# Attention and a six-layer windowed stack on one core: shared memory for stacks and weights, a divided set-up, and the window mask written in tiles of the scores

## The chip, the cores and the metric

The kernel runs on one core of a Trainium2 chip, with five engines: PE (TensorE, matmuls), DVE (VectorE), ACT (ScalarE), POOL (GpSimd) and SP (SyncE, which issues the DMAs). Each engine has its own program; they meet at semaphores. The metric is the device time of one execution in microseconds (us).

## The reference

The input x has 4 sequences of 1024 tokens of 128 features. It is layer-normed, and two branches run on the result; their outputs are added to x.

```
def _L0_attn_ref(x, W_qkv, q_scale, k_scale, W_out):     # 16 heads of 8
    qkv = jnp.einsum('bsd,de->bse', x, W_qkv)
    q, k, v = jnp.split(qkv, 3, axis=-1)
    q = _layernorm(q, q_scale)
    k = _layernorm(k, k_scale)
    ...
    scores = jnp.where(future[None, None, :, :], jnp.finfo(scores.dtype).min, scores)
    attn = jax.nn.softmax(scores, axis=-1)
    ...
def local_attention(q, k, v):                            # 16 heads of 64, windows of 32 tokens
    ...
    bk2, bv2 = (look(bk), look(bv))                      # the window before, then the own one: 64 keys
    ...
    mask = (it < jb) | (it > jb + w) | (jb == -1)
    sim = jnp.einsum('bhwie,bhwje->bhwij', bq, bk2) * QK_SCALE
    sim = jnp.where(mask, -jnp.finfo(sim.dtype).max, sim)
    attn = jax.nn.softmax(sim, -1)
...
for i in range(DEPTH):                                   # 6 layers
    x = attn_layer(shift_tokens(x), Wqkv[i], q_scale[i], k_scale[i], Wo[i]) + x
    x = ffn_layer(shift_tokens(x), ln_g[i], ln_b[i], W1[i], b1[i], W2[i], b2[i]) + x
...
xn = _layernorm(x, axis=-1)
x = x + _L0_attn_ref(xn, ...) + _L0_ffn_ref(xn, ...)
```

## The kernel before

**Preparation** (`prepare`). x is loaded into `xtok` as 32 chunks of 128 tokens, normalised on DVE (`bn_stats`, line 119, then the rest) and turned on PE into `xa`, the transposed input of the layers, and `xb`, that of attention.

**Attention set-up** (the `pre` block of `attention`). q, k and v of 32 chunks are projected; DVE takes means and variances of q and k. Then come 16 turns of 512 columns, alternately q and k: DVE normalises four chunks (line 276), PE turns them into a bank of PSUM (line 252), ACT scales the bank into `full` (line 306) and casts it into a first bf16 part (308), DVE subtracts that part from `full` into `rest` (284), ACT casts the second part (312), POOL subtracts for the third (332), and SP stores the three parts to DRAM (223). There are four slots of `full`, `rest` and `parts`. From DRAM the parts are loaded again (line 189) as stacks, `q_stack` and `k_stack`, for each of four head groups. At the end of the block SP waits for all stores; every engine passes a barrier.

**Attention steps.** 16 steps (4 sequences x 4 head groups) of row maxima, scores (line 506), exponentials on ACT (598), a causal selection on POOL (638) and values on PE (523: 32 columns of weights, 512 f32 columns streamed). `wide_full` counts the blocks of scores that PE has finished, `NS` = 38 in a step. The stacks of a head group are last read in the fourth sequence, those of groups 0 to 2 before those of group 3.

**Set-up of the layers** (`windowed`, a block of its own). SP loads the rope table and the mask; ACT casts the identity and four copies of the mask to bf16 (854, 856); DVE clears some tensors. After a barrier SP issues layer 0's weights and scales (976 to 1002), and the main block begins.

**The layers.** 96 pairs of 128-token chunks (u = 0 and 1; 16 pairs in a layer). Each engine runs its own `body(pair)`, a list written out by hand in which each call works on a pair of a certain lag; pairs 0 to 5 and the last six are unrolled, the rest is a loop. PE's list begins with `scores(pair - 3, 0)`, behind the last projection of the list before, and has `scores(pair - 3, 1)` in its middle. PSUM banks are taken from a ring of 8 in a fixed order of uses (`USES`); `bank_free` makes an engine wait for the last reader of the bank's earlier use: for the first chunk's scores `gated0` and `gated1`, the products of the feed-forward gate on DVE (line 1686), for the second chunk's `k_added`, the rope sums of k (line 1610). `hold` puts values to wait for into registers. `scores` writes the mask into the two banks of scores, as a product of the identity and `mask_bf` (line 1106), and then adds 128 products of 64 x 32 tiles (line 1118), one for each head and window. For the first chunk the mask's copy is chosen by `r % PAIRS_B`, in a register: the first window of a sequence has no window before it.

## Time and profile before

| | us |
|---|---|
| median of 3 runs | 3897.81 (3894.65 to 3899.23) |
| profiled execution, its own time | 3900.27 |
| its span | 3898.5 |
| PE busy in the span | 3697.8 (95%) |
| DVE, POOL, ACT busy | 3220.9 (83%), 3065.0 (79%), 2893.9 (74%) |
| mean granted clock | 0.98 |

The span is what the trace covers; the profiled execution's own time is 1.8 us longer. Busy time counts an engine's instructions, not its waits; a mean over the span mixes stages, so the rows below are taken from single stages.

### The profile page before, as it was taken

The numbers are of one execution on the slowest core, as the hardware profiler recorded it, in microseconds if no ns is written. First come the engines' busy times: TensorE is split into PE (matmuls) and PEld (weight loads), VectorE is DVE, ScalarE is ACT, GpSimd is POOL, SyncE is SP. The second block draws the span as 40 slices with busy tenths as digits, with TensorE's granted clock in tenths as the row PEclk, the third lists the DMA queues.
The fourth block names the chain that finished last, engine by engine and source line by source line (L and its number), as shares of the span: only waits on it lengthen the run. The fifth ranks groups of instructions, "written<-read, shape, count | busy, mean of one in ns | idle before, by whom it ended". The sixth has DMA issues, their size and how long they took to land. (4 is left out here: it accounts for less than half of the span.)

```text
span 3898.5 us, 173964 instructions
## 1 busy us (share of the span) xinstructions
PE 3697.8 (95%) x65792; PEld 2516.8 (65%) x65792; DVE 3220.9 (83%) x6438; ACT 2893.9 (74%) x5873; POOL 3065.0 (79%) x3927
## 2 busy tenths in 40 slices
PE   4899997899999999999999999999999999999997
PEld 2344443577777777777777777777777777777775
DVE  7787884788888888888888888888888888888885
ACT  5466665677777777777777777777777777777774
POOL 4211111889999999999999999999999999999993
PEclk7799998999999999999999999999999999999998
DMA  2422211222222322223222232222232222222222
GB/s 78 75 38 38 38 26 34 80 67 65 65 65 70 87 63 63 64 63 91 64 64 65 65 85 72 65 65 65 65 91 62 64 63 63 74 64 65 65 66 56
DMA packets 176134, 250.64 MB, mean 64 GB/s; under 512 B 46726, under 2 KB 65796, under 8 KB 175108
## 3 DMA queue, kind: packets, MB, share of 16 engines
q1 hardware_dynamic: 176004, 248.94, 26.1%
q8 instruction: 77, 1.26, 0.1%
q14 instruction: 53, 0.43, 0.0%
HBM read 39.08 MB, written 8.39 MB: 12 GB/s over the span
## 5 line engine op out<-in xcount | busy, mean ns | idle before, releaser
L1075 PE MATMUL w_ring<-w_wqkv,w_xs 128*128 (+1 forms) x2304 | 1155.5, 604 | 23.3 <-DMA w_scales<-in_L_ffn_k_scale 19.1
L1466 POOL TENSOR_TENSOR w_qr<-w_raw,w_tc 128x512 f32<-128x512 f32 x384 | 490.4, 1277 | 163.9 <-PE w_ring L1095 157.3
L1480 POOL TENSOR_TENSOR w_qr<-w_qr,w_qrot 128x512 f32<-128x512 f32 x384 | 573.1, 1492 | 0.0
L1075 PEld LDWEIGHTS w_ring<-w_wqkv,w_xs 128*128 128x128 f32 x2304 | 378.2, 191 | 189.3 <-issue 161.1
L1473 POOL TENSOR_TENSOR w_qrot<-w_raw,w_tc 128x512 f32<-128x512 f32 x384 | 486.3, 1278 | 0.0
L1151 PEld LDWEIGHTS w_ring<-w_pts,w_vw 64*64 64x64 f32 x24576 | 378.4, 135 | 96.2 <-issue 96.2
L669 DVE TENSOR_REDUCE a_row_max<-a_ring 128x1 f32<-128x512 f32 (+3 forms) x608 | 361.4, 655 | 87.1 <-PE a_ring L485 62.3
L1266 ACT ACTIVATE w_ksq<-w_ring 128x512 f32<-128x512 f32 x384 | 229.5, 598 | 273.1 <-PE w_ring L1075 273.1
L598 ACT ACTIVATE a_probs<-a_wide 128x512 f32<-128x512 f32 (+1 forms) x608 | 313.8, 582 | 157.3 <-PE a_wide L506 154.7
L638 POOL TENSOR_SCALAR_AFFINE_SELECT a_probs<-a_probs 128x512 f32<-128x512 f32 x128 | 81.6, 638 | 437.2 <-ACT a_probs L598 437.2
L1151 PE MATMUL w_ring<-w_pts,w_vw 64*64 64x32 f32 x24576 | 400.1, 220 | 7.1 <-issue 5.5
L1488 POOL TENSOR_TENSOR w_qr<-w_qr,w_rn 128x512 f32<-128x512 f32 x384 | 398.0, 1047 | 0.0
L1496 POOL TENSOR_TENSOR w_kr<-w_kr,w_rn 128x512 f32<-128x512 f32 x384 | 397.3, 1046 | 0.0
L1165 PEld LDWEIGHTS w_ring<-w_ot,w_wo 128*128 128x128 f32 x3072 | 365.1, 192 | 47.6 <-issue 42.9
L1165 PE MATMUL w_ring<-w_ot,w_wo 128*128 128x128 f32 x3072 | 374.5, 275 | 1.6 <-ACT w_ot L1352 1.2
L1610 DVE TENSOR_TENSOR w_kr<-w_ring,w_turn 128x512 f32<-128x512 f32 x384 | 264.3, 688 | 132.5 <-PE w_ring L1085 132.3
L1595 DVE TENSOR_TENSOR w_turn<-w_ring,w_tc 128x512 f32<-128x512 f32 x384 | 264.7, 689 | 130.5 <-ACT w_ksq L1266 105.2
L1642 DVE TENSOR_TENSOR w_p<-w_p,w_rinv 128x512 f32<-128x512 f32 x384 | 310.1, 827 | 3.0
L1118 PEld LDWEIGHTS w_ring<-w_kt,w_qt 64*32 64x32 f32 x24576 | 254.0, 105 | 88.6 <-issue 88.5
L1345 ACT COPY w_pts<-w_ring 128x512 f32<-128x512 f32 x384 | 215.1, 586 | 127.4 <-PE w_ring L1130 127.3
L1273 ACT ACTIVATE w_qsq<-w_ring 128x512 f32<-128x512 f32 x384 | 230.8, 601 | 101.5 <-PE w_ring L1075 100.4
L1616 DVE TENSOR_REDUCE w_mx<-w_ring 128x8 f32<-128x512 f32 x384 | 247.5, 686 | 58.7 <-PE w_ring L1118 48.3
(158 smaller groups left out, 8649.8 us busy)
## 6 DMA issues: line engine op xcount, KB each, us to landing
w_vw<-w_v SPq DMA_DIRECT2D x1152, 128.0 KB, 2.3
w_vw<-w_v SPq DMA_DIRECT2D x768, 64.0 KB, 2.0
a_q_stack<-q_parts SPq DMA_DIRECT2D x144, 64.0 KB
a_k_stack<-k_parts SPq DMA_DIRECT2D x144, 64.0 KB
w_wqkv<-in_L_ffn_Wqkv SPq DMA_DIRECT2D x6, 1536.0 KB, 6.0
q_parts<-ap_parts SPq DMA_DIRECT2D x8, 384.0 KB, 3.5
k_parts<-ap_parts SPq DMA_DIRECT2D x8, 384.0 KB, 3.4
w_wo<-in_L_ffn_Wo SPq DMA_DIRECT2D x12, 256.0 KB, 3.2
```

The source lines that it names most:

```text
L598: nc.scalar.activation(probs[kc % 2][:, h0:h0 + heads, lo:hi], src, ACT.Exp).then_inc(exp_done, 1)
L669: nc.vector.tensor_reduce(dst, src, AX.X, ALU.max).then_inc(r_done, 1)
L1075: nc.tensor.matmul(bank(what, i, u)[:], xs[u][:], rhs, start=True, stop=True).then_inc(done, 1)
L1151: mm = nc.tensor.matmul(out[HD * e:HD * (e + 1), P * n + BAND * w:P * n + BAND * (w + 1)], vw[u][keys, w, at:at + HD], pts[e][keys, n, BAN ...
L1165: mm = nc.tensor.matmul(bank("wo", 0, u)[:, 0:P], wo[:, n, :], ot[n // 4][:, (n % 4) * P:(n % 4 + 1) * P], start=(n == 0), stop=(n == 7))
L1466: nc.gpsimd.tensor_tensor(by_head(qr[i][:]), by_head(raw[i][:]), wide(table(u, Q_COS)), ALU.mult).then_inc(q_straight[i], 1)
L1473: nc.gpsimd.tensor_tensor(halves(qrot[i][:]), swapped(raw[i][:]), split_table(u, Q_SIN), ALU.mult).then_inc(q_rotated[i], 1)
L1480: nc.gpsimd.tensor_tensor(qr[i][:], qr[i][:], qrot[i][:], ALU.add).then_inc(q_added[i], 1)
L1488: nc.gpsimd.tensor_tensor(by_head(qr[i][:]), by_head(qr[i][:]), factor, ALU.mult).then_inc(q_normal[i], 1)
L1496: nc.gpsimd.tensor_tensor(by_head(kr[i][:]), by_head(kr[i][:]), factor, ALU.mult).then_inc(k_normal[i], 1)
L1595: nc.vector.tensor_tensor(halves(turn[i][:]), swapped(bank("k", i, u)[:]), split_table(u, K_SIN), ALU.mult).then_inc(k_turned_half[i], 1)
L1642: nc.vector.tensor_tensor(p[u][e][:], p[u][e][:], per_head(rinv[:, 8 * e:8 * e + 8]), ALU.mult).then_inc(divided[e], 1)
```

## The change

1. `prepare`: x is loaded by four DMAs with a semaphore each; ident has its own semaphore, for which PE and SP wait.
2. The set-up turns: DVE normalises one chunk of four, ACT three, with a new tensor `shift` (minus mean times rstd); ACT reads the bank straight into the first part and `full` is gone; DVE forms the remainder from the bank; `parts` has 8 slots, `rest` 3; SP's loads of the first stacks stand behind other turns.
3. SP's wait for the stores stands at the head of the attention block.
4. One tensor, `shared`, holds the stacks of head groups 0 to 2 and later the layers' weights, rope table and masks (class `Loads`). SP issues layer 0's loads at the end of the attention block, behind waits on `wide_full`. The block that sets up the layers loads nothing; its ACT prepares the mask's tensors.
5. The mask: eight matmuls of 64 x 32 tiles, one for each window and bank, of a selection `sel` with `mask_bf`; for the first window of the first chunk `sel_first`, which ACT writes once a pair (`choose_rows`).

```diff
+            for b in range(B):
+                some = slice(b * (S // P), (b + 1) * (S // P))
+                sp.dma_start(t.xtok[:, some, :], t.x[b].rearrange("(c p) d -> p c d", p=P)).then_inc(x_loaded[b], 16)
+            sp.dma_start(t.ident[:], t.ident_d).then_inc(ident_loaded, 16)
...
-                for n in range(SLOTS):
-                    sp.wait_ge(stored[n], 16 * (N_TURNS // SLOTS))
...
-                        for k in range(4):
+                        for k in range(1):
...
-                        nc.vector.tensor_tensor(rest[s][:], full[s][:], parts[s][:, 0, :], ALU.subtract).then_inc(rested, 1)
+                        nc.vector.scalar_tensor_tensor(rest[unit % RESTS][:], bank[unit % 4][:], cols[:, unit % 2:unit % 2 + 1],
+                                                       parts[unit % SLOTS][:, 0, :], ALU.mult, ALU.subtract).then_inc(rested, 1)
...
+                def normalise(n):
+                    for k in range(1, 4):
+                        c, w = 4 * (n // 2) + k, n % 2
+                        m = 2 * c + w
+                        nc.scalar.activation(qk[:, w, c, :], qk[:, w, c, :], ACT.Identity, bias=shift[:, m:m + 1],
+                                             scale=rstd[:, m:m + 1]).then_inc(act_normal, 1)
...
-                    nc.scalar.activation(full[s][:], bank[n % 4][:], ACT.Copy, scale=cols[:, n % 2:n % 2 + 1]).then_inc(scaled, 1)
-                    act.wait_ge(scaled, n + 1)
-                    nc.scalar.copy(parts[s][:, 0, :], full[s][:]).then_inc(parted, 1)
+                        act.wait_ge(stored[n % SLOTS], 16 * (n // SLOTS))
+                    nc.scalar.activation(parts[n % SLOTS][:, 0, :], bank[n % 4][:], ACT.Copy, scale=cols[:, n % 2:n % 2 + 1]).then_inc(parted, 1)
+                    if n + 2 < N_TURNS:
+                        normalise(n + 2)
...
         @block.sync
         def _(sp):
+            for n in range(SLOTS):
+                sp.wait_ge(stored[n], 16 * (N_TURNS // SLOTS))
...
+            sp.wait_ge(wide_full, NS * (STEPS - 2))
+            t.loads.load_wqkv(sp, 0, 0)
+            t.loads.load_consts(sp)
+            sp.wait_ge(wide_full, NS * (STEPS - 1))
+            t.loads.load_scales(sp, 0, 0)
+            t.loads.load_masks(sp)
+            t.loads.load_wo(sp, 0)
+            t.loads.load_ffn(sp, 0)
...
+                nc.scalar.copy(mask_bf[:].rearrange("p (j k) -> p j k", j=8), masks[:, MASK].unsqueeze(1).broadcast_to([P, 8, WIN]))
+                nc.scalar.copy(sel_both[:], masks[:, SEL])
+                nc.scalar.activation(sel[:], masks[:, SEL], ACT.Copy, scale=masks[:, ROWS + 1:ROWS + 2])
                 for n in range(PAIRS_B):
-                    nc.scalar.copy(mask_bf[:, n, :].rearrange("p (j k) -> p j k", j=8),
-                                   masks[:, min(n, 1), :].unsqueeze(1).broadcast_to([P, 8, WIN]))
+                    at = ROWS + min(n, 1)
+                    nc.scalar.copy(first[:, n:n + 1], masks[:, at:at + 1])
...
+                hold(pe, r + 1, *[bank_before("sc", e, u, r)[1] for e in range(2)])
+                fixed_wait(pe)
                 for e in range(2):
                     bank_free(pe, "sc", e, u, r)
-                slot = r % PAIRS_B if u == 0 else 1
-                for e in range(2):
-                    nc.tensor.matmul(bank("sc", e, u)[:], ident_bf[:], mask_bf[:, bass.ds(slot, 1), :].rearrange("p s n -> p (s n)"),
-                                     start=True, stop=False, skip_group_check=True)
+                if u == 0:
+                    wait(pe, sel_ready, r + 1)
+                for w in range(4):
+                    for e in range(2):
+                        d = slice(HD * e, HD * (e + 1))
+                        chosen = sel_first if u == 0 and w == 0 else sel
+                        nc.tensor.matmul(bank("sc", e, u)[BAND * w:BAND * (w + 1), :], chosen[d, :], mask_bf[d, :],
+                                         start=True, stop=False, skip_group_check=True)
...
+            def choose_rows(r):
...
+                chunk(act, scored, r, 0, back=2)
+                nc.scalar.activation(sel_first[:], sel_both[:], ACT.Copy, scale=first[:, bass.ds(r % PAIRS_B, 1)]).then_inc(sel_ready, 1)
```

On PE, in the loop's body, the first chunk's mask and scores stand behind a projection (`w_xs`). Before:

```order
L1075 MATMUL w_ring<-w_wqkv,w_xs 128x512 [waits w_k_added0,w_w_early,w_xs_ready]
L966 UNCONDITIONAL_BRANCH
L966 ISA
L1106 ISA [waits w_gated1,w_gated0]
L1106 MATMUL w_ring<-w_mask_bf,w_ident_bf 128x512 x2
L938 ISA
L1118 MATMUL w_ring<-w_kt,w_qt 32x64 [waits w_k_stored1,w_q_stored1,w_q_stored0,w_carried,w_k_stored0,w_consts]
L1118 MATMUL w_ring<-w_kt,w_qt 32x64 x63
```

After:

```order
L1135 MATMUL w_ring<-shared,w_xs 128x512 [waits w_k_added0,w_early,w_xs_ready]
L1056 UNCONDITIONAL_BRANCH
L1056 ISA
L1172 MATMUL w_ring<-w_mask_bf,w_sel_first 32x512 [waits w_gated1,w_sel_ready,w_gated0,consts]
L1172 MATMUL w_ring<-w_mask_bf,w_sel_first 32x512
L1172 MATMUL w_ring<-w_mask_bf,w_sel 32x512 x6
L1028 ISA
L1184 MATMUL w_ring<-w_kt,w_qt 32x64 [waits w_k_stored1,w_q_stored1,w_q_stored0,w_carried,w_k_stored0,consts]
```

The two wide matmuls have become eight small ones, of which the first two read `w_sel_first`; the instruction that forms an address (`L1106 ISA`) is gone, and the first small matmul waits for `w_sel_ready` and `consts` too. The second chunk's mask changes in the same way, without `w_sel_first`.

On ACT, the first set-up turns of attention (`ap_bank` is the PSUM bank of a turn). Before:

```order
L306 ACTIVATE ap_full<-ap_bank,a_cols 128x512 [waits ap_turned,ap_cols_ready]
L308 CAST ap_parts<-ap_full 128x512 [waits ap_scaled]
L306 ACTIVATE ap_full<-ap_bank,a_cols 128x512 [waits ap_turned]
L308 CAST ap_parts<-ap_full 128x512 [waits ap_scaled]
L312 CAST ap_parts<-ap_rest 128x512 [waits ap_rested]
```

After:

```order
L378 ACTIVATE ap_qk<-ap_qk,ap_shift,ap_rstd 128x128 [waits ap_shifts_ready,ap_cols_ready]
L378 ACTIVATE ap_qk<-ap_qk,ap_shift,ap_rstd 128x128 x5
L393 ACTIVATE ap_parts<-ap_bank,a_cols 128x512 [waits ap_turned]
L378 ACTIVATE ap_qk<-ap_qk,ap_shift,ap_rstd 128x128 x3
L393 ACTIVATE ap_parts<-ap_bank,a_cols 128x512 [waits ap_turned]
L378 ACTIVATE ap_qk<-ap_qk,ap_shift,ap_rstd 128x128 x3
L383 CAST ap_parts<-ap_rest 128x512 [waits ap_rested]
```

The scaling into `ap_full` and its cast have become one instruction from the bank, and three normalisations (`ap_qk`) stand in each turn.

On SP, at the end of attention and before the layers. Before:

```order
L162 UNCONDITIONAL_BRANCH [waits a_stacked2,a_stacked3,a_stacked1,a_stacked0]
L845 UNCONDITIONAL_BRANCH [waits barrier_Pool_Activation_PE_DVE_SP_release]
L847 DMA w_rope_tab<-const_rope_tab 128x2048
L848 DMA w_masks<-const_mask_tab 128x128
L842 UNCONDITIONAL_BRANCH [waits w_consts]
L973 UNCONDITIONAL_BRANCH [waits barrier_Pool_Activation_PE_DVE_SP_release]
L976 DMA w_wqkv<-in_L_ffn_Wqkv 128x3072
L983 DMA w_scales<-in_L_ffn_q_scale 128x64
```

After:

```order
L89 DMA shared<-in_L_ffn_Wqkv 128x3072 [waits a_stacked3,a_stacked2,a_wide_full,a_stacked1,a_stacked0]
L82 DMA shared<-const_rope_tab 128x2048
L98 DMA shared<-in_L_ffn_q_scale 128x64 [waits a_wide_full]
L98 DMA shared<-in_L_ffn_q_scale 128x32 x2
L98 DMA shared<-in_L_ffn_k_scale 128x64
L98 DMA shared<-in_L_ffn_k_scale 128x32 x2
L85 DMA shared<-const_mask_tab 128x98
L105 DMA shared<-in_L_ffn_Wo 128x4x128 x2
L109 DMA shared<-in_L_ffn_W 128x682
```

The loads of the first layer, these and ten smaller ones, stand ahead of the barrier that ends attention, behind waits on `a_wide_full`; behind the barrier follow the loads of the loop.

## Rows read from the trace of the kernel before

**Rows 1.** Windows: engine busy us (instructions), PE clock, DMA share, GB/s.
```profile
1988.00:2020.80 32.80, 32.38 (x643) 23.40 (x642) 28.14 (x56) 25.79 (x54) 30.74 (x40) 1.00 0.25 64
800.00:3780.00 2980.00, 2940.31 (x58274) 2124.77 (x58273) 2555.11 (x4995) 2341.72 (x4813) 2763.84 (x3542) 1.00 0.26 68
```

**Rows 2.** List of waits: engine and line, releaser, us, times, longest.
```profile
PE w_ring L1130 <- DVE w_p L1642: 28.3, 95, 1.3
```

**Rows 3.** DMA issues of the first 34 us: KB, us to landing.
```profile
xtok<-in_L_attn_x SPq DMA_DIRECT2D x1, 0.5 KB, 10.0
```

**Rows 4.** Timeline of preparation: start, us, engine, line, what [idle before].
```profile
11.25 6.29 DVE L119 BATCH_NORM_STATS2 pre_stats<-xtok 128x6 f32<-128x128 f32 x32 [11.25 <-DMA ident<-const_ident]
```

**Rows 5.** Timeline of the attention set-up, from projections to turns.
```profile
37.11 0.27 ACT L298 COPY a_v_all<-ap_bank 128x128 f32<-128x128 f32 x1
...
62.74 3.16 DVE L276 TENSOR_SCALAR ap_qk<-ap_qk,ap_mean_var,ap_rstd 128x128 f32<-128x128 f32 x12
...
74.74 2.06 DVE L276 TENSOR_SCALAR ap_qk<-ap_qk,ap_mean_var,ap_rstd 128x128 f32<-128x128 f32 x4
74.85 0.62 ACT L312 CAST ap_parts<-ap_rest 128x512 bf16<-128x512 f32 x1 [0.64 <-DVE ap_rest L284]
...
75.55 1.17 POOL L332 TENSOR_TENSOR ap_parts<-ap_rest,ap_parts 128x512 bf16<-128x512 f32 x1 [1.41 <-ACT ap_parts L312]
```

**Rows 6.** Timeline around the end of the attention set-up.
```profile
105.62 0.41 SPq L223 DMA_DIRECT2D k_parts<-ap_parts  x1
...
111.75 0.10 PEld L482 LDWEIGHTS a_ring<-a_k_stack,a_q_stack 96*128 96x128 bf16 x1 [10.90 <-issue]
```

**Rows 7.** Timeline between attention and the layers.
```profile
664.60 0.38 SPq L847 DMA_DIRECT2D w_rope_tab<-const_rope_tab  x1
...
669.67 0.30 ACT L854 CAST w_ident_bf<-ident 128x128 bf16<-128x128 f32 x1 [13.97 <-DMA w_masks<-const_mask_tab]
669.87 2.17 ACT L856 CAST w_mask_bf<-w_masks 128x512 bf16<-128x512 f32 x4
...
672.30 1.28 ACT L1444 ACT_TABLE_LOAD   x1 [0.26 <-PEq L842]
...
682.65 5.46 PE L1075 MATMUL w_ring<-w_wqkv,w_xs 128*128 128x512 f32 x6 [19.07 <-DMA w_scales<-in_L_ffn_k_scale]
...
684.86 0.43 SPq L1002 DMA_DIRECT2D w_vecs<-in_L_ffn_b  x1
```

**Rows 8.** Windows, line 598 alone (attention's exponentials).
```profile
112.00:628.50 516.50, 294.95 (x570) 0.97 0.26 36
```

**Rows 9.** Groups by form: busy us, mean ns | idle before.
```profile
L1106 PE MATMUL w_ring<-w_mask_bf,w_ident_bf 128*128 128x512 bf16 x204 | 61.6, 384 | 0.4 <-DVE w_hid L1686 0.4
```

**Rows 10.** Timeline of a pair, first chunk's mask and scores.
```profile
2020.46 0.48 DVE L1686 SCALAR_TENSOR_TENSOR w_hid<-w_ring,w_b,w_gl 128x256 f32<-128x256 f32 x1
...
2021.26 0.11 PEld L1106 LDWEIGHTS w_ring<-w_mask_bf,w_ident_bf 128*128 128x128 bf16 x2 [0.96 <-issue]
...
2021.79 1.10 PEld L1118 LDWEIGHTS w_ring<-w_kt,w_qt 64*32 64x32 f32 x104 [0.42 <-issue]
```

**Rows 11.** Same place, sequencer records: duration ns min/median/max, first and last start.
```profile
L1106 PEldq FUSED_REGOPS  x1: 112/112/112, 2021.1 to 2021.1; - x1
...
L58 PEldq EVENT_SEMAPHORE  x3: 51/51/51, 2021.4 to 2021.7; - x3
```

**Rows 12.** Timeline of the same pair, second chunk's mask and scores.
```profile
2005.69 0.11 PEld L1106 LDWEIGHTS w_ring<-w_mask_bf,w_ident_bf 128*128 128x128 bf16 x2 [0.18 <-DVE w_kr L1610]
2005.69 0.60 PE L1106 MATMUL w_ring<-w_mask_bf,w_ident_bf 128*128 128x512 bf16 x2
...
2006.22 1.32 PEld L1118 LDWEIGHTS w_ring<-w_kt,w_qt 64*32 64x32 f32 x128 [0.42 <-issue]
```

**Rows 13.** Timeline of attention, a block of values.
```profile
607.87 1.92 PE L523 MATMUL a_out<-a_probs,a_v_pad 128*32 128x512 f32 x16
...
607.87 0.16 PEld L523 LDWEIGHTS a_out<-a_probs,a_v_pad 128*32 128x32 f32 x8 [0.31 <-POOL a_probs L638]
```

More of the change, by code:

```diff
@@ L94, in prepare @@
         turned = [ctx.enter_context(nc.psum_tensor(f"pre_turned{i}", [P, 512], F32)) for i in range(2)]
-        x_loaded = ctx.enter_context(nc.semaphore("pre_x_loaded"))
+        x_loaded = [ctx.enter_context(nc.semaphore(f"pre_x_loaded{b}")) for b in range(B)]
+        ident_loaded = ctx.enter_context(nc.semaphore("pre_ident_loaded"))
         stats_done = ctx.enter_context(nc.semaphore("pre_stats_done"))
@@ L132, in _ @@
         def _(pe):
+            pe.wait_ge(ident_loaded, 16)
             for n in range(CHUNKS // 4):
@@ L179, in attention @@
         stacked = [sem(f"stacked{n}") for n in range(GROUPS)]
-        FIRST_BACK = 5
+        STORED_FIRST = 4
+        LOADS_AFTER = (5, 6, 7, 8, 9, 9, 10, 10, 11)
+        SLOTS = 8
+        stored = [sem(f"stored{n}") for n in range(SLOTS)]
         TWO_ONES = struct.unpack("<f", struct.pack("<I", 0x3F803F80))[0]
@@ L204, in attention @@
             half = psb("half", [P, 2 * CHUNKS])
-            SLOTS = 4
-            full = [psb(f"full{n}", [P, 512]) for n in range(SLOTS)]
+            shift = psb("shift", [P, 2 * CHUNKS])
+            RESTS = 3
             parts = [psb(f"parts{n}", [P, 3, 512], BF16) for n in range(SLOTS)]
-            rest = [psb(f"rest{n}", [P, 512]) for n in range(SLOTS)]
+            rest = [psb(f"rest{n}", [P, 512]) for n in range(RESTS)]
             bank = [pre.enter_context(nc.psum_tensor(f"ap_bank{n}", [P, 512], F32)) for n in range(4)]
@@ L813, in windowed @@
         ring = banks("ring", 8)
-        w_early, w_wo, w_ffn, consts = sem("w_early"), sem("w_wo"), sem("w_ffn"), sem("consts")
+        w_early, w_wo, w_ffn, consts = loads.early, loads.out, loads.ffn, loads.consts
         xs_ready = sem("xs_ready")
@@ L1418, in body @@
                 exps(pair - 2, 1, 1)
+                choose_rows(pair - 1)
                 build_xs(pair, 0)
@@ L1838, in shape_constants @@
     seen = (j >= i % BAND) & (j <= i % BAND + BAND)
-    seen_first = seen & ((i >= BAND) | (j >= BAND))
-    masks = np.stack([np.where(m, f(0.0), f(MASKED)) for m in (seen_first, seen)], 1).astype(f)
+    row = i % WIN
+    mask = np.where(row < BAND, np.where(seen, f(0.0), f(MASKED)), np.where(j < BAND, f(MASKED), f(0.0)))
+    rows = np.concatenate([np.ones((P, 1)), np.where(row < BAND, 1.0, 0.0)], 1)
+    masks = np.concatenate([mask, np.where(i % BAND == np.arange(BAND)[None, :], 1.0, 0.0), rows], 1).astype(f)
     later = np.where(np.arange(P)[None, :] > np.arange(P)[:, None], f(MASKED), f(0.0)).astype(f)
```

182 lines of the change are left out of this document (103 added, 79 removed).

## Prediction

> **What bounds the kernel now.** I read the busy share by stage first. Between 800 and 3780 us, PE works 2940 of 2980 us, and in one period of the pair loop (32.80 us) it works 32.38, with POOL at 30.74, DVE at 28.14 and ACT at 25.79 [rows 1]. So PE sets the loop, and POOL is some 2 us a pair behind it. The one wait of PE in the loop that the list of waits shows is short: 28.3 us in 95 pairs for the probabilities that DVE divides, 0.30 a pair [rows 2]. A tenth of a microsecond taken out of PE's list in a pair is therefore worth 96 x 0.1 = 10 us, as long as DVE's and POOL's work follows; what is taken off another engine is worth nothing there. The first 112 us and the change of stage at 664 to 683 us are different: there each engine waits in turn, and a piece of the chain is worth its own length, once.
>
> **The change, part by part.** The sum is made against the profiled run, 3900.27 us (span 3898.5); the median of the three runs shown is 2.46 lower, and I take that off at the end.
>
> *Preparation.* The first statistics start at 11.25, when x and ident have both landed (x, issued at 0.88, takes 10.0 us), and the 32 of them take 6.29, 0.197 each [rows 3, 4]. With four loads and a wait for each, the first three batches are done while the last lands. If the pieces land one after the other, the last 8 start at about 11 and end at 11 + 8 x 0.197 = 12.6 in place of 17.54: 5 us saved. Three more issues stand ahead of ident in SP's queue, but nothing needs ident before the normalised tiles. Bounds: if all pieces land together only the wait for ident is gained, 11.25 - 10.88 = 0.4; at best 5.5. I take 5, because ident, issued behind x, also landed behind it: the queue seems to be served in order.
>
> *Set-up turns.* DVE spends 2.06 us of a turn on four normalisations, beside the remainder of 512 columns; the first normalisations start at 62.74 and the last of 16 stores is issued at 105.62 [rows 5, 6]. After the change, DVE has one normalisation and one remainder, and ACT has three normalisations, the first part and the second part: ACT becomes the bound. Its list from 62.74 on: 0.26 for the new shift on DVE ahead, 48 normalisations and 32 copies of 512 columns. A copy of 512 is 0.62; a 128-column copy is 0.27 [rows 5]. 48 x 0.27 + 32 x 0.62 = 32.8, so ACT ends at 95.8; the last subtraction on POOL (1.17) and the issue bring the last store to about 97.7, against 105.62: 8 us saved. With ACT's instructions overlapping by 0.1 it would be 13, with every one 0.05 longer 4. I take 8.
>
> *The wait for the stores.* Attention's first weight load is at 111.75, 6.1 us after the last store was issued, since SP waited for all stores inside the set-up block [rows 6]. Now SP waits in the next block, so PE starts as soon as the issue (0.41) and a barrier (about 0.4; 672.04 to 672.30 in [rows 7] shows one of 0.26) are over: 6.1 - 0.8 = 5.3 saved, 2 if another engine ends late. Group 0's first batch, which PE needs first, has been loaded by then. Behind SP's wait stand the other loads of the stacks, which start no later after the stores than before.
>
> *Layer 0's loads.* Between 664.60 and 682.65 the chain is: rope table and mask are issued, ACT waits for the mask until 669.67, casts until 672.04, a barrier until 672.30, then SP issues the weights (the last small ones at 684.86), and PE's first projection waits for the scales until 682.65, 19.07 us [rows 7]. After the change, everything is loaded in attention's last steps: the counters on which SP waits are 532 and 570 blocks of scores, and ACT has finished 570 by 628.5 [rows 8], 36 us before the issue at 664.60; the whole train of issues takes 13 us, so it has landed. What stays is ACT's set-up: a cast of the mask (0.6), two small ones (0.25 each) and eight of a single column (about 0.2), 2.5 in all, from 664.6 to 667.1; barrier 0.26; table load 1.28; and xs, a copy of 128 columns like the cast of 0.30 [rows 7]: PE at about 669, or 13.6 us saved. Bounds 11 (the first steps of the loop wait for POOL's table instead) to 15 (the column casts overlap).
>
> *The mask.* Per pair, two chunks. Before, each has two matmuls 128x128 of 512 columns (0.384 each by itself [rows 9], 0.60 for the two, so 0.22 apart), then a change to tiles of 64x32 for 128 scores; after, eight matmuls of 64x32 tiles and 512 columns, then the scores in the same tiling. The first chunk: DVE's product ends at 2020.94, PE's sequencer forms the mask's address (112 ns at 2021.1), the mask's weights go in at 2021.26, three semaphore instructions follow at 2021.4 to 2021.7, and the scores start at 2021.79 [rows 10, 11]. That chain is the sequencer's; PE's own work does not show in it. The address is gone, a wait for the chosen rows takes its place in part, and the six more matmuls must be dispatched. The price of a dispatch: 128 weight loads and matmuls of the scores go in 1.32 [rows 12], or (1.32 - 0.10) / 64 = 19 ns a pair of row groups; six are 0.11. So the mask starts at about 2021.10, and the scores 0.53 + 0.11 later, at 2021.74: 0.06 saved. The second chunk: weights at 2005.69, scores at 2006.22, 0.53 for two matmuls 0.22 apart and about 0.09 in which the array changes its tiling [rows 12]. Eight tiles together cover the array once, so they stream in 0.22; then the sequencer's 0.35 plus 0.11 is later: 0.46 against 0.53, 0.07 saved. Together 0.13 a pair, 96 x 0.13 = 12 us. Both ends: nothing at all or -0.05 (an extra semaphore instruction behind the gate costs about 0.13, the spacing of those three), and 0.75 if the sequencer is ahead everywhere and only the streaming counts (scores at 2021.32 in place of 2021.79, and 0.25 behind the mask in place of 0.53: 0.47 + 0.28). ACT's selection of the rows, once a pair, is hidden: ACT is busy 25.79 of 32.80 [rows 1], and the rows are chosen many steps before the scores; without that cover it would cost 0.3 a pair.
>
> That eight tiles stream together is an inference. The nearest row: values of attention, tiles of 128x32, 16 matmuls of 512 f32 columns in 1.92 us, with eight weight loads within 0.16 while the first four stream [rows 13]; four tiles side by side go together, and their weights do not wait for the matmul that is under way on the same rows. The Trainium skill ("TensorE: Matmul & The Clock Gate", Part 3, what overlaps and what doesn't) says that a weight load overlaps a matmul in flight only when its row group differs. By that rule our eight would go two at a time; the values' loads, all on one row group, are not held up so [rows 13].
>
> Sum: 5 + 8 + 5.3 + 13.6 = 32 once, and 12 in the loop: 44. 3900.27 - 44 = 3856, less 2.46: **3853 us**.
>
> **The rivals.** (A) *The sequencer keeps ahead and only the array counts.* Then the loop gains 0.47 + 0.28 = 0.75 a pair at most, 0.47 if only one chunk does so: 45 to 72 us, and 3853 + 12 - 45 = 3820 down to 3793. For it: the semaphores of the second chunk run within the mask's stream already. Against: in the first chunk they demonstrably set the time. (B) *The loop gains nothing*, because PE's next wait, for DVE's division (0.30 a pair, [rows 2]), grows by what was saved, or an extra semaphore eats it: 3853 + 12 = 3865, and 3874 if the turns of the set-up save only 4 and x lands all at once as well. For it: that wait is there today. Against: DVE is idle 4.7 us a pair [rows 1], room enough to follow. (C) *The change's early loads do nothing*, the first projection waiting for something else: 3853 + 13.6 = 3867; the rows give no candidate for so long a wait. (D) *The other side: the eight mask matmuls go two at a time.* A weight load that waits for the matmul on its rows makes four streams of 0.22 = 0.88 before the scores. In the first chunk, 0.88 from 2021.10 gives 2021.98, 0.19 later than today; in the second 0.88 against 0.53, 0.35 later. 0.54 a pair is 52 us lost against 32 gained: 3900 - 2.5 + 20 = 3918. It decides from 0.33 a pair on (32 / 96), that is when the mask takes 0.16 a chunk more than now. The values' loads speak against it [rows 13], though for another shape of tile. This is also what the rule of the Trainium skill named above would give.
>
> **How the numbers follow.** The forecast has 0.54, A 0.16, B and C together 0.21, D 0.09. The forecast's own range, with the set-up at 25 to 37 and the loop at 4 to 25, is 3836 to 3869. For 8 in 10 I go to 3815 below (most of A lies at its lower gain; its far end is left out) and to 3878 above, which takes in B and C and leaves out D. A measurement of this kernel tells a change from none at about 0.2%, 8 us. Faster by more than that: 0.88 (forecast, A, B, C); within: 0.04 (D with a partial serialisation); slower: 0.08.
>
> **What would show it.** Statistics start before 11 and end near 12.6; stores in the set-up some 2.0 apart; attention's first weight load near 93; the first projection about 5 us after attention's last addition, not 18; in the loop, the first load of the scores 0.6 behind the first of the mask (D: 0.9; A: 0.3), and a pair's period of 32.67. The prediction is wrong if the period moves by more than 0.2 either way, or if PE's wait for the division grows by as much as the mask shrinks.

## The result and the profile after

The changed kernel takes 3855.91 us (median of 4 runs, 3852.82 to 3857.34), against 3898.52 for the kernel before (4 runs); the ratio is 0.989 with a 95% interval of 0.9879 to 0.9902. That is 43 us less where 44 were forecast, and 3 us from the predicted time. The sum came out right while several of its terms did not, as the stages show; so close a hit is luck. The span of the profile after is 3853.0 us.

The trace, from preparation to the first steps of attention (start, length, engine, line, what it does, and in brackets the idle time before it and who ended it):

```profile
10.54 1.65 DVE L189 BATCH_NORM_STATS2 pre_stats<-xtok 128x6 f32<-128x128 f32 x8 [0.17 <-DMA xtok<-in_L_attn_x]
...
79.40 0.69 ACT L393 ACTIVATE ap_parts<-ap_bank,a_cols 128x512 bf16<-128x512 f32 x1
...
79.98 1.26 ACT L378 ACTIVATE ap_qk<-ap_qk,ap_shift,ap_rstd 128x128 f32<-128x128 f32 x3
...
81.65 0.69 ACT L393 ACTIVATE ap_parts<-ap_bank,a_cols 128x512 bf16<-128x512 f32 x1
...
95.35 0.37 SPq L299 DMA_DIRECT2D k_parts<-ap_parts  x1
...
98.10 0.10 PEld L577 LDWEIGHTS a_ring<-shared 96*128 96x128 bf16 x1 [7.04 <-DMA shared<-k_parts]
...
102.04 0.31 SPq L266 DMA_DIRECT2D shared<-q_parts  x1
...
124.03 1.97 DVE L764 TENSOR_REDUCE a_row_max<-a_ring 128x4 f32<-128x512 f32 x3 [1.69 <-PE a_ring L580]
```

The statistics end at 12.19, 5.35 us earlier than in [rows 4]. The next three rows are one turn of the set-up on ACT, without its second part, which starts at 81.14: 79.40 to 81.65, 2.25 us, without a gap. Instructions overlap at their ends: from the start of the three normalisations to that of the second part it is 1.16, 0.39 for each. The last store leaves at 95.35 ([rows 6]: 105.62), and attention's first weight load starts at 98.10 ([rows 6]: 111.75), not when the barrier lets it, but when a stack's load has landed. At 102.04 SP, which has waited for all stores, issues the first load of the other groups' stacks. The last row is a new wait: at the second head group's first maxima DVE waits 1.69 us for PE, which waits for that group's stacks. In the kernel before, the other groups' loads began together with attention:

```profile
111.75 0.28 SPq L189 DMA_DIRECT2D a_q_stack<-q_parts  x1
```

Both waits differ from trace to trace. In the runs below that have the same set-up turns and the same loads of stacks, the first weight load comes 1.0 to 2.7 us behind the last store (2.75 here), and the second wait is 0.95 to 2.5 us long.

The change of stage:

```profile
652.37 0.69 DVE L816 TENSOR_TENSOR xtok<-a_ring,xtok 128x512 f32<-128x512 f32 x1 [1.01 <-PE a_ring L646]
653.36 0.62 ACT L942 CAST w_mask_bf<-shared 128x512 bf16<-128x512 f32 x1 [8.90 <-PEq L233]
...
657.05 5.49 PE L1135 MATMUL w_ring<-shared,w_xs 128*128 128x512 f32 x6 [4.72 <-ACT w_xs L1325]
```

Nothing is loaded here any more ([rows 7]): ACT's casts begin at 653.36, behind the barrier, and the first projection starts at 657.05. Now the loop, two chunks of a pair and the mask of the next pair:

```profile
1989.10 0.48 DVE L1760 SCALAR_TENSOR_TENSOR w_hid<-w_ring,shared,w_gl 128x256 f32<-128x256 f32 x1
...
1989.81 0.12 PEld L1172 LDWEIGHTS w_ring<-w_mask_bf,w_sel_first 64*32 64x32 bf16 x2 [0.87 <-issue]
...
1990.30 1.34 PEld L1184 LDWEIGHTS w_ring<-w_kt,w_qt 64*32 64x32 f32 x128 [0.35 <-issue]
...
2006.42 0.66 PE L1196 MATMUL w_ring<-ident,w_p 128*128 128x128 f32 x4 [0.29 <-DVE w_p L1716]
...
2007.04 0.14 PEld L1172 LDWEIGHTS w_ring<-w_mask_bf,w_sel 64*32 64x32 bf16 x8 [0.20 <-issue]
2007.07 0.41 PE L1172 MATMUL w_ring<-w_mask_bf,w_sel 64*32 64x512 bf16 x8
...
2007.46 1.47 PE L1184 MATMUL w_ring<-w_kt,w_qt 64*32 64x64 f32 x128
...
2022.39 0.12 PEld L1172 LDWEIGHTS w_ring<-w_mask_bf,w_sel_first 64*32 64x32 bf16 x2 [0.87 <-issue]
```

The first chunk: gate at 1989.58, mask's weights at 1989.81, scores' weights at 1990.30 ([rows 10]: 2020.94, 2021.26, 2021.79, so 0.72 from gate to scores in place of 0.85). The second: eight weight loads in 0.14 us, eight matmuls of 512 columns in 0.41 together (the profile models the ends of matmuls, so the starts tell more), scores 0.39 behind the mask ([rows 12]: 0.53). A period is 2022.39 - 1989.81 = 32.58 in place of 32.80; over 80 pairs in the middle of the layers the means are 32.58 and 32.81. PE's wait for DVE's division is 0.29 in this pair and has not grown: 28.3 us in the list of waits, as in [rows 2].

By stage, from the rows, in us:

| stage | before | after | gained | forecast |
|---|---|---|---|---|
| to the end of the statistics | 17.54 | 12.19 | 5.35 | 5 |
| on to the last store | 88.08 | 83.16 | 4.92 | 8 |
| on to attention's first weight load | 6.13 | 2.75 | 3.38 | 5.3 |
| attention, to the barrier after it | 552.85 | 555.26 | -2.41 | 0 |
| on to the first projection | 18.05 | 3.69 | 14.36 | 13.6 |
| layers and finish, to the span's end | 3215.85 | 3195.95 | 19.90 | 12 |
| span | 3898.5 | 3853.0 | 45.5 | 44 |

These are two traces, and the last stage is not firm to a few us: in the traces of five runs below whose layers are those of the changed kernel (rows apart, two and two, stacks early, late loads, x in one DMA) it takes 3197 to 3204, 12 to 19 less than before. The period is firmer, and gives 0.23 x 96 = 22. Part of the difference lies at the start of the layers: from the mask of the first pair to that of the fifth it is 133.5 us before (706.38 to 839.90) and 136.4 here (680.82 to 817.21), in the other runs with the mask in tiles up to 143, in those with the wide mask 133 to 134. So the tiles seem to cost 3 us or more there; why was not looked into.

### The profile page after: what moved, and what is told of

It is laid out like the page before. It is cut to its first block and busy times, and to the rows that moved or that the text cites. A ratio compares the mean times of both kernels' runs of the same rounds, so it can differ in the third digit from the quotient of the medians.

```text
span 3853.0 us, 176449 instructions
## 1 busy us (share of the span) xinstructions
PE 3672.5 (95%) x66944; PEld 2523.9 (66%) x66944; DVE 3196.5 (83%) x6391; ACT 2919.4 (76%) x6003; POOL 3063.6 (80%) x3927
## 5 line engine op out<-in xcount | busy, mean ns | idle before, releaser
L1135 PE MATMUL w_ring<-shared,w_xs 128*128 (+1 forms) x2304 | 1157.3, 605 | 10.0 <-ACT w_xs L1325 4.7
L1135 PEld LDWEIGHTS w_ring<-shared,w_xs 128*128 128x128 f32 x2304 | 378.8, 191 | 176.9 <-issue 143.6
L1231 PEld LDWEIGHTS w_ring<-w_ot,shared 128*128 128x128 f32 x3072 | 365.2, 192 | 47.4 <-issue 42.6
L1231 PE MATMUL w_ring<-w_ot,shared 128*128 128x128 f32 x3072 | 374.4, 275 | 1.5 <-ACT w_ot L1425 1.2
L1184 PE MATMUL w_ring<-w_kt,w_qt 64*32 64x64 f32 x24576 | 284.1, 225 | 14.4 <-issue 6.4
```

Of the source, the lines that this page charges most:

```text
L1135: nc.tensor.matmul(bank(what, i, u)[:], xs[u][:], rhs, start=True, stop=True).then_inc(done, 1)
L1184: mm = nc.tensor.matmul(bank("sc", e, u)[rows, WIN * j:WIN * (j + 1)], qt[u][d, j, rows], kt[u][d, j, BAND * w:BAND * w + WIN], start=Fals ...
L1231: mm = nc.tensor.matmul(bank("wo", 0, u)[:, 0:P], wo[:, n, :], ot[n // 4][:, (n % 4) * P:(n % 4 + 1) * P], start=(n == 0), stop=(n == 7))
```

## The experiments

Most of them change one thing in the changed kernel; each time stands beside its own runs of the kernel before, whose medians lay between 3899.2 and 3900.9. The rows of the loop show one pair each; the mean of 80 pairs lies within 0.06 us of every period given.

### The wide mask again

```diff
-                for w in range(4):
-                    for e in range(2):
-                        ...
-                        nc.tensor.matmul(bank("sc", e, u)[BAND * w:BAND * (w + 1), :], chosen[d, :], mask_bf[d, :],
+                slot = r % PAIRS_B if u == 0 else 1
+                for e in range(2):
+                    nc.tensor.matmul(bank("sc", e, u)[:], ident_bf[:], mask_bf[:, bass.ds(slot, 1), :].rearrange("p s n -> p (s n)"),
```

> The changed kernel with the mask of before: two 128x128 matmuls, their address formed in a register, no selection of rows. Theory (the whole of the loop's 20 us comes from the mask's tiles): the pair's period goes back from 32.58 to 32.81 us and the time to 3856 + 21 = 3877 us. Rival (the mask is worth the 12 us of the prediction, and the rest comes from elsewhere in the change): period 32.71, time 3868 us.

Measured: 3874.63 us (ratio 0.9936, 0.9919 to 0.9953), 18.7 above the changed kernel. PE's timeline, masks (line 1158) and the first chunk's scores (1170):

```profile
1993.43 0.60 PE L1158 MATMUL w_ring<-w_mask_bf,w_ident_bf 128*128 x2
1993.96 1.48 PE L1170 MATMUL w_ring<-w_kt,w_qt 64*32 64x64 f32 x128
...
2010.05 0.66 PE L1182 MATMUL w_ring<-ident,w_p 128*128 128x128 f32 x4 [0.28 <-DVE w_p L1694]
2010.65 0.61 PE L1158 MATMUL w_ring<-w_mask_bf,w_ident_bf 128*128 128x512 bf16 x2
...
2026.22 0.60 PE L1158 MATMUL w_ring<-w_mask_bf,w_ident_bf 128*128 x2
```

The gap between mask and scores is 0.53 again, the period 2026.22 - 1993.43 = 32.79. The loop's gain is the mask's, and larger than 12. The two rows in the middle are the second chunk's: its mask starts 0.60 behind the turn of the probabilities (`w_p`), which will be compared below.

### The wide mask at a fixed address

```diff
-                slot = r % PAIRS_B if u == 0 else 1
+                slot = 1
...
-                    nc.tensor.matmul(bank("sc", e, u)[:], ident_bf[:], mask_bf[:, bass.ds(slot, 1), :].rearrange("p s n -> p (s n)"),
+                    nc.tensor.matmul(bank("sc", e, u)[:], ident_bf[:], mask_bf[:, slot, :],
```

> As the run with the wide mask, but every chunk takes the mask of inner windows, at a fixed address: the choice for the first window of a sequence is left out, and with it the register instruction ahead of the mask. Theory (the instruction that forms the address lies on the sequencer's path, 0.16 us, and the waits behind the mask follow it): first chunk 0.16 to 0.19 earlier, period 32.62 to 32.65, time 3859 to 3862 us. Rival (the address is hidden behind other work): 3877 us as with the wide mask.

Measured: 3858.49 us (0.9891, 0.9874 to 0.9907).

```profile
1990.85 0.59 PE L1158 MATMUL w_ring<-w_mask_bf,w_ident_bf 128*128 128x512 bf16 x2
1991.37 1.48 PE L1170 MATMUL w_ring<-w_kt,w_qt 64*32 64x64 f32 x128
...
2023.47 0.59 PE L1158 MATMUL w_ring<-w_mask_bf,w_ident_bf 128*128 128x512 bf16 x2
```

The period is 2023.47 - 1990.85 = 32.62, and yet the gap behind the mask is still 0.52 here. So the instruction that forms the address cost its 0.17 us a pair in full, as it stood between the gate and the mask. Most of the mask's gain thus does not come from the tiles: they add 0.04 a pair to it, 3858.5 to 3855.9, where the runs of the two kernels overlap. (This kernel leaves out the choice for the first window. One that keeps it, and forms the address ahead of the gate, was not run.)

### The eight matmuls, one half of the rows first

```diff
-                for w in range(4):
-                    for e in range(2):
+                for e in range(2):
+                    for w in range(4):
```

> The changed kernel with its eight mask matmuls in another order: four on one half of the rows, then four on the other. Theory (a tile's weights do not wait for a matmul that streams through other columns of the same rows): scores still follow the mask by 0.50 and 0.38 us, time 3856 +- 3 us. Rival (such a load waits): four streams of 0.22 us one after another in each half, scores 0.9 us behind the mask or more, some 0.9 us a pair, time 3935 to 3945 us.

Measured: 3855.64 us (0.9887, 0.987 to 0.9903).

```profile
2007.18 0.41 PE L1172 MATMUL w_ring<-w_mask_bf,w_sel 64*32 64x512 bf16 x8
2007.56 1.47 PE L1184 MATMUL w_ring<-w_kt,w_qt 64*32 64x64 f32 x128
```

Eight in 0.41 us, scores 0.38 behind, as in the other order (0.39). Here a tile's weights do not wait for a matmul that streams through other columns of the same rows. The rival is out: one load held up by its neighbour would show as 0.2 us more.

### The waits of the scores ahead of the mask

```diff
-                hold(pe, r + 1, *[bank_before("sc", e, u, r)[1] for e in range(2)])
+                hold(pe, r + 1, 2 * r + (u + 1), *[bank_before("sc", e, u, r)[1] for e in range(2)])
                 fixed_wait(pe)
+                for i in range(2):
+                    chunk(pe, k_stored[i], r, u)
+                    chunk(pe, q_stored[i], r, u)
+                chunk(pe, carried, r, u)
+                if u == 0:
+                    wait(pe, sel_ready, r + 1)
                 for e in range(2):
                     bank_free(pe, "sc", e, u, r)
-                if u == 0:
-                    wait(pe, sel_ready, r + 1)
...
-                hold(pe, 2 * r + (u + 1))
-                fixed_wait(pe)
-                ...
-                chunk(pe, carried, r, u)
```

In the first chunk the mask's own wait for the chosen rows moves ahead of the gate as well.

> The changed kernel with the waits of the scores (stored k and q, carried k) ahead of the mask's own waits, so that no sequencer instruction stands between mask and scores. Theory (the gap between mask and scores, 0.50 and 0.38 us, is the sequencer's register instruction and three semaphore instructions at 0.11 us): the gap falls to the streaming, 0.22 to 0.30 us, in both chunks; up to 0.3 us a pair, time 3827 us, or 3840 if the wait for DVE's division takes half of it back. Rival (the gap is the array's: streaming and draining): no change, 3856 us. Second rival (one of these waits ends later than the mask's gate): the mask is late, time above 3860 us.

Measured: 3823.23 us (0.9806, 0.979 to 0.9822), 33 less than the changed kernel.

```profile
2008.00 0.39 PE L1176 MATMUL w_ring<-w_mask_bf,w_sel_first 64*32 64x512 bf16 x2
...
2008.21 1.46 PE L1182 MATMUL w_ring<-w_kt,w_qt 64*32 64x64 f32 x128
...
2024.44 0.66 PE L1194 MATMUL w_ring<-ident,w_p 128*128 128x128 f32 x4 [0.44 <-DVE w_p L1714]
2025.24 0.41 PE L1176 MATMUL w_ring<-w_mask_bf,w_sel 64*32 64x512 bf16 x8
2025.46 1.46 PE L1182 MATMUL w_ring<-w_kt,w_qt 64*32 64x64 f32 x128
...
2040.30 0.39 PE L1176 MATMUL w_ring<-w_mask_bf,w_sel_first 64*32 64x512 bf16 x2
```

The scores now follow the mask by 0.21 and 0.22, and the period is 32.30 (32.27 in the mean over 80 pairs, which makes 30 of the 33 us). But the second chunk gains nothing by it: from the turn of the probabilities to the scores it is 2025.46 - 2024.44 = 1.02, against 2007.46 less 2006.42, 1.04, in the changed kernel. The mask itself is 0.15 later (0.80 behind the turn instead of 0.65), since a wait now stands behind the last gate and costs its time there: in the records of PE's sequencer one more semaphore instruction starts at 2025.13, behind that of the gate at 2025.03. And the wait for DVE's division has grown, from 0.29 to 0.44 in this pair, from 28.3 to 38.1 us in the list of waits. The first chunk gives it all: from the gate (2007.85) to the scores 0.36, where the changed kernel has 0.75 (1989.58 to 1990.33). Of these 0.39, 0.28 are the gap behind the mask, and 0.11 lie ahead of it, where the wait for the chosen rows stood.

### The same order with the wide mask

The edit is that of the run before, made in the kernel with the wide mask.

> The run with the wide mask (3874.6 us), with the waits of the scores ahead of the mask as in the run with the waits first. Theory (behind the wide mask the scores wait for the array: two streams of 0.22 us and the change of tiling; the sequencer is done by then in both chunks): the gap stays 0.54 us in both, period 32.80 us, time 3872 to 3877 us. Rival (the prediction's reading: in the first chunk the sequencer's instructions set the gap): it falls by 0.1 us or more in the first chunk, period 32.7 or less, time below 3866 us.

Measured: 3889.87 us (0.997, 0.996 to 0.9979): 15 slower than with the wide mask alone. The expected time was wrong, the expected gap right:

```profile
2000.62 0.60 PE L1164 MATMUL w_ring<-w_mask_bf,w_ident_bf 128*128 x2
2001.15 1.48 PE L1170 MATMUL w_ring<-w_kt,w_qt 64*32 64x64 f32 x128
...
2017.26 0.66 PE L1182 MATMUL w_ring<-ident,w_p 128*128 128x128 f32 x4 [0.29 <-DVE w_p L1694]
2018.05 0.59 PE L1164 MATMUL w_ring<-w_mask_bf,w_ident_bf 128*128 128x512 bf16 x2
2018.58 1.48 PE L1170 MATMUL w_ring<-w_kt,w_qt 64*32 64x64 f32 x128
```

The gap stays 0.53 in both chunks, with no instruction of the sequencer in it (the address is still formed ahead of the mask): behind the wide mask the scores wait for the array. The loss is the second chunk's mask. It stands 0.79 behind the turn of the probabilities, as late as in the run before, and not 0.60 as with the wide mask alone; the next first mask is at 2033.59, a period of 32.97. In the run before, the first chunk pays for it; here nothing does.

### The mask twice

The kernel with the waits first, and each mask matmul done a second time.

```diff
-                for w in range(4):
+                for again, w in [(n, w) for n in range(2) for w in range(4)]:
...
-                                         start=True, stop=False, skip_group_check=True)
+                                         start=again == 0, stop=False, skip_group_check=True)
```

> The kernel with the waits first, and the eight mask matmuls done twice (the masked scores get twice the large negative number, the others nothing). Theory (with the sequencer's instructions out of the way, the gap between mask and scores is the array's streaming, 0.21 us for eight tiles together): each chunk's gap grows by 0.21 to 0.43 us, 0.4 us a pair, time 3823 + 40 = 3863 us. Rival (the gap is dispatch, and the streams are hidden in it): eight more dispatches of 10 to 20 ns, 0.1 to 0.15 a chunk, 3843 to 3852 us.

Measured: 3857.68 us (0.989, 0.9875 to 0.9905), 34 more than with the mask once.

```profile
2007.21 0.66 PE L1194 MATMUL w_ring<-ident,w_p 128*128 128x128 f32 x4 [0.29 <-DVE w_p L1714]
2008.01 0.62 PE L1176 MATMUL w_ring<-w_mask_bf,w_sel 64*32 64x512 bf16 x16
2008.44 1.46 PE L1182 MATMUL w_ring<-w_kt,w_qt 64*32 64x64 f32 x128
```

The gap doubles, 0.22 to 0.43: it is the streaming of eight tiles together. The 34 us are 6 short of the theory's 40, as the wait for DVE's division falls back, from 0.44 to 0.29 here and from 38.1 to 28.4 us in the list of waits: what PE loses here, it waits less there.

### Two normalisations on each engine

```diff
-                        for k in range(1):
+                        for k in range(2):
...
-                    for k in range(1, 4):
+                    for k in range(2, 4):
```

> The changed kernel with two normalisations of a set-up turn on DVE and two on ACT (one and three before). Theory (ACT's list bounds the turn: first part, three normalisations at 0.39 to 0.49 us each and the second part make its 2.25 us): the turn falls by one normalisation to 1.86 us, the last store leaves about 5 us earlier, near 90.3, time 3851 us. Rival (the turn is bound by the chain through PE, the bank and DVE's remainder, not by ACT's list): it stays at 2.2 us or more, 3856 us.

Measured: 3852.53 us (0.9875, 0.9859 to 0.9892). The time alone can't tell this from the changed kernel; the stage can:

```profile
81.54 0.72 ACT L393 ACTIVATE ap_parts<-ap_bank,a_cols 128x512 bf16<-128x512 f32 x1
...
83.40 0.73 ACT L393 ACTIVATE ap_parts<-ap_bank,a_cols 128x512 bf16<-128x512 f32 x1
...
93.12 0.10 PEld L577 LDWEIGHTS a_ring<-shared 96*128 96x128 bf16 x1 [7.40 <-DMA shared<-k_parts]
```

A turn is 83.40 - 81.54 = 1.86 us, less by 0.39, one normalisation, and attention starts at 93.12, 5 us earlier. ACT bounds the turn.

### The stacks earlier

```diff
-        LOADS_AFTER = (5, 6, 7, 8, 9, 9, 10, 10, 11)
+        LOADS_AFTER = (5, 5, 6, 6, 7, 7, 8, 8, 9)
...
-            for n in range(SLOTS):
-                sp.wait_ge(stored[n], 16 * (N_TURNS // SLOTS))
             for hg in range(1, GROUPS):
...
+            for n in range(SLOTS):
+                sp.wait_ge(stored[n], 16 * (N_TURNS // SLOTS))
```

ACT waits for all stores at the head of its attention block as well, since its tensors take the memory of `parts`.

> The changed kernel with the first head group's stacks loaded behind turns 5 to 9 instead of 5 to 11, the stacks of the other groups of the first sequence not behind the wait for all stores, and ACT waiting for the stores in their place. Theory (attention's first weight load waits for the last of the first group's loads, and the second group's maxima wait 1.7 us for theirs, which were issued late): attention's first weight load 1.5 to 2 us earlier, near 96.3, the 1.7 us wait gone, together 3.5 us, time 3852 us. Rival (the loads are as late, because they share the DMA queues with the stores): 98.1 as before, 3856 us.

Measured: 3853.05 us (0.988, 0.9863 to 0.9896). Half of the theory holds:

```profile
97.04 1.24 SPq L299 DMA_DIRECT2D k_parts<-ap_parts  x1
...
98.69 0.10 PEld L577 LDWEIGHTS a_ring<-shared 96*128 96x128 bf16 x1 [6.82 <-DMA shared<-k_parts]
...
122.76 1.88 DVE L766 TENSOR_REDUCE a_row_max<-a_ring 128x4 f32<-128x512 f32 x3
```

The wait at the second group's maxima is gone (DVE goes on at 122.76 with no idle time before it). But the last issue of a store takes 1.24 us instead of 0.37 and begins at 97.04 (95.4 to 96.2 in the runs with the stacks as in the change and x in four DMAs), and attention starts at 98.69, no earlier: the loads that were moved ahead hold up SP's stores. In the first 143 us of the layers, 654.50 to 797.50 here and 657.00 to 800.00 in the changed kernel, the granted clock is 0.91 here and 0.95 there, and PE gets through 2137 instead of 2264 instructions. A few us in the set-up are below what the whole time can show.

### Layer 0's loads after attention

```diff
-            sp.wait_ge(wide_full, NS * (STEPS - 2))
-            t.loads.load_wqkv(sp, 0, 0)
...
+            @block.sync
+            def _(sp):
+                loads.load_consts(sp)
+                loads.load_masks(sp)
+                loads.load_wqkv(sp, 0, 0)
...
```

> The changed kernel with layer 0's loads issued after attention instead of in its last steps. Theory (the early loads are worth the whole difference in the change of stage): the first projection follows attention's last addition by 17 to 18 us instead of 4.0, time 3856 + 13 to 14 = 3870 us. Rival (the shorter casts and the missing second round of loads are worth a third of it): 9 to 10 us, 3865 us.

One run: 3871.23 us.

```profile
651.43 0.69 DVE L807 TENSOR_TENSOR xtok<-a_ring,xtok 128x512 f32<-128x512 f32 x1 [1.01 <-PE a_ring L637]
...
672.18 4.60 PE L1135 MATMUL w_ring<-shared,w_xs 128*128 128x512 f32 x6 [20.78 <-ACT w_xs L1325]
```

From the end of attention's last addition (652.12) to the first projection it is 20.06 us, against 657.05 - 653.06 = 3.99 in the changed kernel and 18.35 in the kernel before (from 664.30): 16 us, somewhat more than expected, as all loads now stand in front of one barrier. The early loads are the change of stage's whole gain.

### x in one DMA

```diff
-            for b in range(B):
-                some = slice(b * (S // P), (b + 1) * (S // P))
-                sp.dma_start(t.xtok[:, some, :], t.x[b].rearrange("(c p) d -> p c d", p=P)).then_inc(x_loaded[b], 16)
+            sp.dma_start(t.xtok[:], t.x.rearrange("b (c p) d -> p (b c) d", p=P)).then_inc(x_loaded[0], 16)
```

> The changed kernel with x in one DMA again, ident still apart. Theory (the four loads let 24 of the 32 statistics run while x lands): the statistics start at 10.9 and end at 17.2 instead of 12.1, and all that follows is 5 us later, time 3861 us. Rival (the gain was the wait for ident): they end at 12 to 13, 3856 us.

One run: 3864.57 us, 8.7 more; the stage shows 5.2 of it, and the rest of a single run stays open:

```profile
11.08 6.28 DVE L187 BATCH_NORM_STATS2 pre_stats<-xtok 128x6 f32<-128x128 f32 x32 [11.08 <-DMA xtok<-in_L_attn_x]
```

The statistics end at 17.36 in place of 12.19. Ident's own semaphore gives 0.17 (11.08 against 11.25), the four loads the rest.

### What the runs point to, together

The waits first; in the second chunk the bank that comes free last is waited for last (`for e in ((0, 1), (1, 0))[u]`); two normalisations on each engine; the later groups' stacks not behind the wait for all stores, for which ACT waits too, with the first group's loads where the change has them.

> The changed kernel with the waits first; in the second chunk the gate of the bank that comes free last is waited for last; two normalisations on each of DVE and ACT; the first sequence's other stacks not behind the wait for all stores. Theory (each cause is a piece of its own chain, so the gains add): 3823 less 5 for the turns, less 2 for the second group's wait, less 0.1 us a pair for the gate, of which the wait for DVE's division may take half: 3806 to 3811 us, with the period near 32.2 us. Rival (PE's wait for the division takes all of what the gate gives, and the stacks are late again): 3816 to 3820 us.

Measured: 3807.27 us (median of 5 runs, 3804.97 to 3809.05; ratio 0.9764, 0.9751 to 0.9777), 49 less than the changed kernel.

```profile
90.53 1.39 SPq L299 DMA_DIRECT2D k_parts<-ap_parts  x1
...
95.41 0.10 PEld L577 LDWEIGHTS a_ring<-shared 96*128 96x128 bf16 x1 [9.83 <-DMA shared<-k_parts]
...
2001.85 0.39 PE L1178 MATMUL w_ring<-w_mask_bf,w_sel_first 64*32 64x512 bf16 x2
...
2018.30 0.66 PE L1196 MATMUL w_ring<-ident,w_p 128*128 128x128 f32 x4 [0.45 <-DVE w_p L1716]
2018.99 0.41 PE L1178 MATMUL w_ring<-w_mask_bf,w_sel 64*32 64x512 bf16 x8
2019.21 1.46 PE L1184 MATMUL w_ring<-w_kt,w_qt 64*32 64x64 f32 x128
...
2034.05 0.39 PE L1178 MATMUL w_ring<-w_mask_bf,w_sel_first 64*32 64x512 bf16 x2
```

The period is 32.20. The second chunk's mask is 0.69 behind the turn (0.80 with the waits first), its scores 0.91 (1.04 in the changed kernel). The division's wait is 0.45 in this pair: it is next in line. The last store is issued at 90.53, but attention starts only at 95.41, when the stacks have landed: 4.9 us behind the last store, where it was 2.75, so part of the shorter turns has become a wait for loads.

## Why the prediction was right, and where not

**Preparation: right.** 5 forecast, 5.35 measured: the pieces of x land one after the other (DVE's four batches of statistics start at 5.12, 6.92, 8.73 and 10.54), and the run with x in one DMA takes it back.

**Turns: right mechanism, a term mis-sized.** ACT did become the bound, as two and two show. But a normalisation of 128 columns was priced at 0.27, the row of a plain copy out of PSUM, and takes 0.39 of a turn, by the rows above and by the run with two and two. The copies of 512 columns overlap as well, 0.58 and 0.51 from start to start where 0.62 was taken, so that a turn is 2.25 us instead of some 2.05. 8 forecast, 4.9 measured. By itself a normalisation is 0.49 long (mean of the 48). A factor for each partition costs ACT something of its own: in the change of stage, 32 columns take 0.21 as a plain copy (line 943, at 653.89) and 0.32 with such a factor (944, at 654.01). That is half of the 0.22 between 0.27 and 0.49; a normalisation also has a shift and reads SBUF, and how the other half is divided was not tested. The Trainium skill ("VectorE: DVE Perf Modes", The TRN2 errata) gives ACT a fixed cost for each instruction that is higher from SBUF than from PSUM; for 128 columns its table makes 352 and 300 cycles, and at the clock that it states an estimate by it is 0.29 and 0.25 us. The copy (0.27) agrees with it nearly; the normalisation (0.49) is well above, and that table has no term for a factor or a shift.

**The wait for the stores: a step failed.** The prediction took the first group's stacks to be loaded by then, and the other groups' loads to start no later after the stores than before. The first is wrong: PE waits for the first group's last load until 98.10 (3.4 gained instead of 5.3; in the other traces with these turns and loads, 3.4 to 5.1). The second is nearly so (6.7 us behind the last store, 6.1 before), but attention now starts 3.9 us ahead of these loads, where both began at 111.75 before, and that is the second group's wait. Of its 1.69 us some are made up: DVE closes that group's maxima at 151.18, 53.1 behind the first weight load, and before at 163.80, 52.1 behind it. So the wait makes 1.0 of the 2.4 that this stage lost. The other 1.4 arise later and stay open; in the traces of the other runs that part lies between 1.5 less and 1.4 more than in the kernel before. That the wait moved and did not vanish is shown by the stacks' early run, where the second of these waits is gone.

**Layer 0's loads: right.** 13.6 forecast, 14.4 measured, 16 when undone. ACT's set-up was counted too long: its terms, with eight casts of a single column, make 2.7 and not 2.5, and the kernel has only four such casts, so that it takes 1.3 us (653.36 to 654.68).

**The mask: direction right, size wrong, and one reading wrong.** The sequencer is the part of PE that works through waits, register instructions and dispatch; the array is the part that multiplies. The step that failed is "That chain is the sequencer's; PE's own work does not show in it", of the first chunk's gap. The wide mask keeps its 0.53 in the first chunk (0.52 with a fixed address) also when all waits stand ahead of it: the array set that gap in both chunks. So three things follow otherwise than worked out. The address, which stood ahead of the mask, was worth 0.17 a pair. Only with the tiles is the gap the sequencer's, since it falls to 0.21 when the waits stand ahead. And it is 0.49 and 0.39, where 0.64 and 0.46 were forecast: 0.11 was too much for the dispatch of six more matmuls (eight weight loads take 0.14 above, two 0.12), and in the first chunk it was laid on top of a gap that the array had set. Not all of this is gained: the first chunk's mask starts 0.23 behind the gate, where 0.16 was forecast and 0.32 was before (the wait for the chosen rows makes 0.11 of it, as the waits-first run shows), and the second chunk's 0.65 behind the turn of the probabilities, where it was 0.60. From gate to scores, and from turn to scores, 0.13 and 0.10 are saved, 0.23 a pair instead of 0.13: 20 us by stage for 12. By the prediction's own sign, a period that moves by more than 0.2, the mask's part is wrong: it moved by 0.22. Rival A (streaming alone) is what the waits-first run makes of it, 0.21 and 0.22.

**Rival D** (two at a time) would have needed scores 0.9 behind the mask; the changed kernel has 0.49 and 0.39, the run with the rows apart 0.38. The rule of the Trainium skill ("TensorE: Matmul & The Clock Gate", Part 3, what overlaps and what doesn't), by which a weight load overlaps a matmul in flight only when its row group differs, does not hold in these traces for tiles in other columns: with four loads on one row group in a row, the eight matmuls still take 0.41. **Rival B's** wait for the division did not grow in the changed kernel (28.3 us in all, as before), but does (to 38.1) once PE gains 0.3 a pair more.

The total was right because the terms' errors cancelled, which is luck: 32 forecast and 25.6 measured ahead of the loop, 12 and 19.9 in it.

## What to carry to other kernels

A gap between two instructions of an engine has two possible owners, the sequencer and the array. Instructions of the sequencer that lie within the gap do not make it the sequencer's: the two chunks had the same gap, 0.53, and the array set both. A run that moves the waits out of the gap shows which it is. Waits for things that are long done belong ahead of the wait that ends last, and that one belongs last of all: 33 us here for the order of some waits, and 15 lost with the wide mask, where the last gate got a wait behind it and the gap stayed the array's. A wait for stores that is moved over a barrier must be followed to the loads that stand behind it.

## What was not expected of the hardware

Eight weight loads of 64x32 tiles go in 0.14 us and their eight matmuls of 512 columns in 0.41, hardly longer than one such matmul is (0.39); what comes next starts 0.21 behind the first of them when no wait stands between. ACT's activation of 128 columns with a scale and a shift for each partition takes 0.49 by itself and 0.39 in a row, against 0.27 for a plain copy of 128 out of PSUM. The first 143 us of the layers had a granted clock of 0.95 in the changed kernel's profile, 0.91 in that of the stacks' early run: that stretch differs by several us from trace to trace (the first four pairs take 136.4 and 142.8), and hides changes of that size elsewhere.
